# Summing the weighted weight rows with ScalarE and adding DMAs, and moving the group mean and ScalarE's splits of G in the prologue

## What was changed

ScalarE multiplies the raw rows by their columns in place, once their splits are done. DMAs issued by GpSimd that add into their destination then sum the four chunks: the even and the odd ones, then the two sums. `first_full` of chunks 2 and 3 goes from VectorE to ScalarE. The group mean's matmul stands inside the last step of G, the weight vectors' matmuls inside the last step of U, and the group variance's directly behind G. ScalarE's splits of G stand between the splits of the second weight pair. The diff, cut to its core:

```diff
         w_hi, w_lo = ([t[:, w, :, :] for w in range(2)] for t in (p_hi, p_lo))
-        weighted = [run_max, all_max, run_sum]
-        chunk = all_sum
+
+        weighted = [raw[0][:, 2 * CT - 2, :], raw[0][:, 2 * CT - 1, :], raw[1][:, 2 * CT - 1, :]]
         later_full = stage[:, :, :].rearrange("p m n -> p (m n)").rearrange("p (k n) -> p k n", k=CT)
...
             def weight_vector(v, dst):
-                pe.wait_ge(s_weighted[v], CT)
+                pe.wait_ge(s_rows_sum[v // 2], DMA)
                 for i in range(CT):
...
                 nc.tensor.matmul(ps_var, avg[:, :], spread[:, :], start=True, stop=True).then_inc(s_var, 1)
-            def product_step(w, k, dst):
+            def product_step(w, k, dst, between=None):
                 pe.wait_ge(s_wlo[w], k + 1)
...
                         pe.wait_ge(s_prod_lo[0], 1)
+                    if i == 2 and between:
+                        between()
                     a = three(dst(i), w_hi[w][:, 2 * k, cs], w_lo[w][:, 2 * k, cs], w_hi[w][:, 2 * k + 1, :],
                               w_lo[w][:, 2 * k + 1, :], k == 0, k == CT - 1)
                     if k == CT - 1:
                         a.then_inc(s_prod[w], 1)
+            def first_mean():
+                pe.wait_ge(s_avg, DMA)
+                group_mean(0)
+
+            def first_vectors():
+
+                pe.wait_ge(s_norm, 5)
+                pe.wait_ge(s_ones, 1)
+                weight_vector(0, ps_kd)
+                weight_vector(1, ps_tb)
+
             for k in range(CT):
-                product_step(0, k, lambda i: ring[:, i, :])
-            pe.wait_ge(s_avg, DMA)
-            group_mean(0)
-            product_step(1, 0, lambda i: bank(i - CT))
+                product_step(0, k, lambda i: ring[:, i, :], first_mean if k == CT - 1 else None)
             group_var(0)
-            for k in range(1, CT):
-                product_step(1, k, lambda i: bank(i - CT))
-
-            pe.wait_ge(s_norm, 5)
-            pe.wait_ge(s_ones, 1)
-            weight_vector(0, ps_kd)
-            weight_vector(1, ps_tb)
+            for k in range(CT):
+                product_step(1, k, lambda i: bank(i - CT), first_vectors if k == CT - 1 else None)
             def t_units(b):
...
                                      scale=h_scale[:, k:k + 1]).then_inc(s_hf, 1)
+            def weighted_rows(w, sides, k):
+                act.wait_ge(s_wlo[w], k + 1)
+                for side, bias in sides:
+                    rows = raw[w][:, 2 * k + side, :]
+                    nc.scalar.activation(rows, rows, ACT.Identity,
+                                         scale=col[:, bias + k:bias + k + 1]).then_inc(s_rows[w], 1)
+
+            def first_full(k):
+
+                act.wait_ge(s_rows_sum[0], DMA)
+                if k == CT - 1:
+                    act.wait_ge(s_vec, 2)
+                nc.scalar.activation(h_full(0)[:, k, :], xs[:, 0, k, :], ACT.Identity, bias=h_bias[:, k:k + 1],
+                                     scale=h_scale[:, k:k + 1]).then_inc(s_first[k], 1)
+
             for k in range(CT):
                 weight_part(0, k)
-            for k in range(CT):
-                weight_part(1, k)
+            act.wait_ge(s_col, DMA)
+            for k in (0, 2, 1, 3):
+                weighted_rows(0, ((0, BQ), (1, BK)), k)
+            weight_part(1, 0)
+            weight_part(1, 1)
             for i in range(CT):
                 product_part(0, i, g_hi, ring[:, i, :])
+            weight_part(1, 2)
             act.wait_ge(s_norm, NORM)
-            for k in range(CT):
-                h_part(0, k)
+            h_part(0, 0)
+            h_part(0, 1)
+            weight_part(1, 3)
+            h_part(0, 2)
+            h_part(0, 3)
+            first_full(2)
+            first_full(3)
+            for k in (0, 2, 1, 3):
+                weighted_rows(1, ((1, BV),), k)
             for i in range(CT):
...
                     if b == 0:
-                        act.wait_ge(s_weighted[2], CT)
+                        act.wait_ge(s_vec, 3)
                 nc.scalar.activation(stage[:, m, :], bank(u), ACT.Identity,
...
             nc.gpsimd.tensor_tensor(rstd[:, :], minus_half[:, :], minus_half[:, :], ALU.add).then_inc(s_warm, 1)
-            def weighted_rows(v, w, side, bias, k):
-                pool.wait_ge(s_w[w][k], 2 * DMA)
-                rows, by = raw[w][:, 2 * k + side, :], col[:, bias + k:bias + k + 1].to_broadcast([P, C])
-                if k == 0:
-                    nc.gpsimd.tensor_tensor(weighted[v][:, :], rows, by, ALU.mult).then_inc(s_weighted[v], 1)
-                else:
-                    pool.wait_ge(s_weighted[v], k)
-                    nc.gpsimd.tensor_tensor(chunk[:, :], rows, by, ALU.mult).then_inc(s_chunk[v], 1)
-                    pool.wait_ge(s_chunk[v], k)
-                    nc.gpsimd.tensor_tensor(weighted[v][:, :], weighted[v][:, :], chunk[:, :],
-                                            ALU.add).then_inc(s_weighted[v], 1)
+            def rows(w, k):
+
+                return raw[w][:, 2 * k + w:2 * k + 2, :]
+
+            def add_rows(w):
+
+                sides = 2 - w
+                pool.wait_ge(s_rows[w], 2 * sides)
+                nc.gpsimd.dma_start(rows(w, 2), rows(w, 0), accum_op=ALU.add).then_inc(s_even[w], DMA)
+                pool.wait_ge(s_rows[w], 4 * sides)
+                nc.gpsimd.dma_start(rows(w, 3), rows(w, 1), accum_op=ALU.add).then_inc(s_odd[w], DMA)
+
+            def sum_rows(w):
+                pool.wait_ge(s_even[w], DMA)
+                pool.wait_ge(s_odd[w], DMA)
+                nc.gpsimd.dma_start(rows(w, 3), rows(w, 2), accum_op=ALU.add).then_inc(s_rows_sum[w], DMA)
             def inverse_deviation(n):
...
                 nc.gpsimd.tensor_tensor(rstd[:, :], veps[:, :], minus_half[:, :], ALU.pow).then_inc(s_rstd, 1)
-            pool.wait_ge(s_col, DMA)
-            for k in range(CT):
-                weighted_rows(1, 0, 1, BK, k)
+            add_rows(0)
             inverse_deviation(0)
-            for k in range(CT):
-                weighted_rows(2, 1, 1, BV, k)
+            sum_rows(0)
+            add_rows(1)
+            sum_rows(1)
             def key_dot_all(b):
...
                                         ALU.subtract).then_inc(s_wlo[w], 1)
-            def weighted_rows(k):
-                rows, by = raw[0][:, 2 * k, :], col[:, BQ + k:BQ + k + 1]
-                if k == 0:
-                    a = nc.vector.tensor_scalar(weighted[0][:, :], rows, by, None, ALU.mult)
-                else:
-                    dve.wait_ge(s_weighted[0], k)
-                    a = nc.vector.scalar_tensor_tensor(weighted[0][:, :], rows, by, weighted[0][:, :], ALU.mult,
-                                                       ALU.add)
-                a.then_inc(s_weighted[0], 1)
-
             def product_rest(w, i, dst_lo, dst_hi, src):
...
             def h_rest(n, k):
-                dve.wait_ge(s_hf, n * CT + k + 1)
+                if n == 0:
+                    dve.wait_ge(s_first[k], 1)
+                else:
+                    dve.wait_ge(s_hf, (n - 1) * CT + k + 1)
                 dve.wait_ge(s_hhi, n * CT + k + 1)
...
             def first_full(k):
-                if k == 0:
-
-                    dve.wait_ge(s_wlo[0], CT)
-                    dve.wait_ge(s_weighted[0], CT)
-                    dve.wait_ge(s_weighted[1], CT)
-                    dve.wait_ge(s_norm, NORM)
+
+                dve.wait_ge(s_even[0], DMA)
+                dve.wait_ge(s_odd[0], DMA)
+                dve.wait_ge(s_norm, NORM)
                 nc.vector.tensor_scalar(h_full(0)[:, k, :], xs[:, 0, k, :], h_scale[:, k:k + 1], h_bias[:, k:k + 1],
-                                        ALU.mult, ALU.add).then_inc(s_hf, 1)
+                                        ALU.mult, ALU.add).then_inc(s_first[k], 1)
             for k in range(CT):
                 weight_rest(0, k)
-                weighted_rows(k)
             for q in range(CT * NB):
                 stats_part(0, q)
             stats_close(0)
             weight_rest(1, 0)
             about_mean(0)
+            variance(0)
             product_rest(0, 0, g_lo, g_hi, ring[:, 0, :])
             weight_rest(1, 1)
-            variance(0)
-            weight_rest(1, 2)
-            weight_rest(1, 3)
             affine(0)
             first_full(0)
+            weight_rest(1, 2)
             first_full(1)
             h_rest(0, 0)
-            first_full(2)
+            weight_rest(1, 3)
             h_rest(0, 1)
-            first_full(3)
+            for i in range(1, CT):
+                product_rest(0, i, g_lo, g_hi, ring[:, i, :])
             h_rest(0, 2)
             h_rest(0, 3)
-            for i in range(1, CT):
-                product_rest(0, i, g_lo, g_hi, ring[:, i, :])
             dve.wait_ge(s_vec, 2)
```

(8 more changed lines are left out.)

## The program it belongs to

```python
h = group_norm(x, gn_w, gn_b)                    # x: (16, 512, 32, 32), 32 groups
hf = h.reshape(Bx, Cx, N)                        # N = 1024
qkv = jnp.einsum('oc,bcn->bon', qkv_w, hf) + qkv_b[None, :, None]
q, k, v = jnp.split(qkv, 3, axis=1)
q = q.transpose(0, 2, 1)
v = v.transpose(0, 2, 1)
attn = jnp.einsum('bnc,bcm->bnm', q, k) * scale
attn = jax.nn.softmax(attn, axis=-1)
o = jnp.einsum('bnm,bmc->bnc', attn, v)
o = o.transpose(0, 2, 1)
o = jnp.einsum('oc,bcn->bon', out_w, o) + out_b[None, :, None]
return x + o.reshape(Bx, Cx, Hx, Wx)
```

## Where the time went without the edit

| | us |
|---|---|
| median of 3 runs (2143.25 to 2144.91) | 2144.46 |
| the profiled execution | 2143.81 |
| its span in the trace | 2141.3 |
| PE busy in the span | 2119.0 (99%) |
| DVE busy | 1394.7 (65%) |
| ACT busy | 791.7 (37%) |
| POOL busy | 291.3 (14%) |

### Profiler output for the unedited kernel

The page is one execution under the profiler, slowest core; times in us unless marked ns, Lnnn a source line. Parts: engine busy times, 40 slices in busy tenths (PEclk is TensorE's granted clock), DMA queues, the critical chain, the costliest instruction groups (busy, mean ns, idle before and its releaser), DMA issues.

```text
span 2141.3 us, 23159 instructions
## 1 busy us (share of the span) xinstructions
PE 2119.0 (99%) x9340; PEld 1753.9 (82%) x9340; DVE 1394.7 (65%) x1891; ACT 791.7 (37%) x1165; POOL 291.3 (14%) x117
## 2 busy tenths in 40 slices
PE   6999999999999999999999999999999999999999
PEld 5888888888888888888888888888888888888887
DVE  8584775837658485674856758477583866848555
ACT  3351524416144261433515234152442614326141
POOL 4111110201112011110111101111020111101110
PEclk9999999999999999999999999999999999999999
DMA  3101020010200102001010100102001020010001
GB/s 121 41 16 64 2 79 2 21 59 2 79 2 30 50 1 79 2 35 46 11 69 2 68 12 21 59 2 79 2 20 60 2 79 2 34 47 6 35 1 39
DMA packets 47770, 73.79 MB, mean 34 GB/s; under 512 B 20304, under 2 KB 21040, under 8 KB 47664
## 3 DMA queue, kind: packets, MB, share of 16 engines
q1 hardware_dynamic: 47664, 72.32, 9.7%
HBM read 38.32 MB, written 33.98 MB: 34 GB/s over the span
## 4 chain that ended last, share of the span: by engine, by line
PE 98%; DVE 1%; issue 0%; DMA 0%; SPq 0%; ACT 0%; DVEq 0%
PE ring L192 33%; PE ring L193 33%; PE ring L194 33%; DVE p_lo L488 0%; DVE stats L510 0%; DMA xs<-wq 0%; DVE xs L574 0%; DVE run_max L497 0%; DVE g_lo L503 0%; DVE h_lo L543 0%; SPq L148 0%; ACT p_hi L326 0%; DVE h_bias L538 0%; DVE h_scale L534 0%; PE small L216 0%
## 5 line engine op out<-in xcount | busy, mean ns | idle before, releaser
L192 PE MATMUL ring<-h_hi,tv_hi 128*128 128x512 f32 x1024 | 398.5, 389 | 0.0
L194 PE MATMUL ring<-h_hi,tv_lo 128*128 128x512 f32 x1024 | 398.4, 389 | 0.0
L193 PE MATMUL ring<-h_lo,tv_hi 128*128 128x512 f32 x1024 | 398.3, 389 | 0.0
L192 PE MATMUL ring<-p_hi,tv_hi 128*128 128x512 f32 x1024 | 398.3, 389 | 0.0
L193 PE MATMUL ring<-p_lo,tv_hi 128*128 128x512 f32 x1024 | 398.3, 389 | 0.0
L194 PE MATMUL ring<-p_hi,tv_lo 128*128 128x512 f32 x1024 | 398.3, 389 | 0.0
L386 ACT ACTIVATE tv_hi<-ring,t_bias 128x512 fp32r<-128x512 f32 x128 | 88.3, 690 | 674.5 <-PE ring L194 674.5
L365 ACT ACTIVATE stage<-ring,keybias 128x512 f32<-128x512 f32 x256 | 173.3, 683 | 271.8 <-PE ring L194 262.4
L370 ACT ACTIVATE stage<-stage 128x512 f32<-128x512 f32 x256 | 161.5, 631 | 208.9 <-DVE stage L636 208.9
L615 DVE SCALAR_TENSOR_TENSOR tv_lo<-ring,t_bias,tv_hi 128x512 fp32r<-128x512 f32 x128 | 95.8, 750 | 202.9 <-ACT tv_hi L386 202.9
L631 DVE TENSOR_TENSOR run_max<-run_max,stage 128x512 f32<-128x512 f32 x192 | 131.8, 686 | 144.1 <-ACT stage L365 140.9
(11 more groups left out here) (104 smaller groups left out, 2931.3 us busy)
## 6 DMA issues: line engine op xcount, KB each, us to landing
xs<-x_in SPq DMA_DIRECT2D x64, 512.0 KB, 5.8
out<-xs SPq DMA_DIRECT2D x128, 256.0 KB, 2.0
xs<-wk SPq DMA_DIRECT2D x4, 256.0 KB, 3.8
xs<-wq SPq DMA_DIRECT2D x4, 256.0 KB, 4.4
stage<-wv SPq DMA_DIRECT2D x4, 256.0 KB, 8.4
stage<-wo_t SPq DMA_DIRECT2D x4, 256.0 KB, 9.0
stats_d<-stats SPq DMA_DIRECT2D x15, 24.0 KB, 2.5
of_group<-stats_d SPq DMA_DIRECT2D x15, 24.0 KB, 1.7
```

The lines of the kernel that those rows point to most:

```text
L192: nc.tensor.matmul(ps_out, st_hi, m_hi, start=first, stop=False)
L193: nc.tensor.matmul(ps_out, st_hi, m_lo, start=False, stop=False)
L194: return nc.tensor.matmul(ps_out, st_lo, m_hi, start=False, stop=last)
```

## A guess before measuring

VectorE bounds the prologue, and TensorE never waits from T on. T starting near 35 us gains 10 us, the faster matmul start 0.5 to 1 us, taking 2144 us to 2134 us, range 2131 to 2140.

## Timing with the edit

The kernel needs nearly the same time, 0.44% less.

The changed kernel takes 2135.9 us (median of 6 runs, 2134.65 to 2136.72), against 2144.95 us before (6 runs): a ratio of 0.9956, 95% interval 0.9946 to 0.9967. The profiled execution took 2135.79 us, with a span of 2132.8 us, 8.5 us less than before.

What follows compares the result with a forecast made beforehand.

Steps and rivals of the forecast that it cites:

- VectorE's chain: Prologue, ahead of T: statistics end some 4 us earlier, and `h_scale` comes at about 23 us instead of 28.9.
- T's start: End of the prologue: U ends near 32 us, 3 us for DMA sums and ScalarE's longer program, T starts near 35 us.
- the orders: TensorE's prologue: the group mean in G's last step costs no wait, and U follows G almost without a gap; not priced separately.
- I expect no wait behind it: Behind T: U's rows and the key dot have all of T's 22 us to finish, so no wait.
- the clock: T's first matmuls, 0.43 us apart instead of 0.24 for nearly 4 us: about half that loss may go, 0.5 to 1 us.
- The rival: Prologue: slow adding DMAs, 8 us a sum, hold h's last chunk and second-pair loads past 45 us; 2149 us; chance of slower 0.04.

## Afterwards

### Why the prediction was right, and where it missed

**Main cause.** The gain comes from taking GpSimd's elementwise work out of the prologue, where it lengthened VectorE's instructions. With GpSimd's weighting left out of the kernel before, and nothing else moved, the kernel took 2135.26 us, against 2135.9 us for the whole change and 2144.95 us before. Beside GpSimd's multiplications and additions a 128x1024 rest took 2.06 to 2.31 us, a weighting step 1.52 us and a full chunk of h 1.6 us; without them 1.22, 0.74 and 0.8 us. Ahead of T, the first unit of image 0, this adds up to 9.6 us of VectorE's time. VectorE was the bottleneck of the prologue before, and TensorE never waits for anything once the prologue is done, so this shortens the span.

The rest of the change nearly cancels. With GpSimd's weighting left out alone T started at 36.80 us; with VectorE's weighting and two full chunks moved too, in the new orders and without the first pair's sums, at 33.05 us; with these sums, as in the change, at 35.05 us. So T started 1.75 us earlier than with GpSimd's weighting left out, and at full pace, where that kernel lost 2.4 us to a slow start; the new wait behind T and the slow stretch after it take 3.6 us back.

This agrees with the Trainium skill, page SBUF — State Buffer, section SBUF: two separate sides: GpSimd shares a port pair with VectorE instructions that read two inputs from SBUF or run in a 2-port mode, as an exclusive lock, not a split of bandwidth. By it the loser waits a whole instruction; a rest's 1.22 us and a GpSimd step's 1.04 us make an estimated 2.26 us, near the 2.31 us seen. `h_scale`, of only 128x4 elements, took 1.00 us beside GpSimd and 0.15 us without. The statistics, with one input, took 0.67 us each beside GpSimd and 0.68 us without. The full chunks of h have one input too and were lengthened; whether they run in a 2-port mode no trace shows.

**Right: VectorE's chain.** The prediction had the statistics some 4 us earlier and `h_scale` at about 23 us. The statistics ended 4.6 us earlier and `h_scale` started at 21.9 us instead of 28.9.

**Right: T's start.** It put T near 35 us, from a floor of 32 us, U's end without any delay, and 3 us for the adding DMAs and ScalarE's longer program. T started at 35.05 us. With the first pair's sums left out it started at 33.05 us and the kernel took 2133.13 us, so the DMAs cost 2 us at T's start, through VectorE's 3.0 us wait ahead of its first full chunk of h; the other 1 us above the floor was not priced by a run. U did follow G without a gap, but held a 1.8 us wait inside, and ended as T started and not near 32 us.

**Right by luck: the orders.** The prediction credited moving the group mean and never priced ScalarE's splits of G. The orders alone, with the weighting left on VectorE and GpSimd, gave nothing (2143.81 us). But the new weighting alone, in the orders of before, gave nothing either (2143.99 us): the adding DMAs delay the second pair's last chunk from about 20.5 to 25.5 us, and ScalarE's splits of G stood behind it. Putting back only ScalarE's order in the changed kernel took it to 2139.95 us. The new order is not a gain of its own: on ScalarE it keeps the DMAs' delay off the path, which is worth 4 us. Another 4 us come from TensorE's and VectorE's orders: with the orders of before on all three engines VectorE's last rest of h waited 3.0 us for ScalarE's full chunk, with G's rests behind it, and TensorE waited 4.5 us ahead of T.

**Wrong: "I expect no wait behind it".** The prediction said that the key dots had all of T's 22 us to finish. TensorE waited 1.9 us ahead of the first scores, and its matmuls then started 0.43 us apart instead of 0.23, 1.7 us more. GpSimd spends about 5.9 us ahead of its first all-reduce. Before, this lay from 39.2 to 45.0 us and cost nothing, as GpSimd then still waited 6.8 us for VectorE's key dots:

```profile
44.99 0.40 POOL L461 PARTITION_ALL_REDUCE bqk<-bb_sum  x1 [5.76 <-issue]
52.22 6.14 POOL L447 PARTITION_ALL_REDUCE xs<-xs  x1 [6.82 <-DVE xs L552]
```

The change puts it behind the second pair's last adding DMA, from 42.9 to 48.9 us, so the key bias ended at 58.2 us, with VectorE's rests of T behind it, and the scores needed those at 57.8 us. With the small bias all-reduce moved ahead of those DMAs the wait was gone and the kernel took 2132.11 us, 3.8 us less. The trace of before showed the 5.8 us stretch on GpSimd, hidden; the prediction has no term for it.

**Off in size: the clock.** The prediction gave T's slow start back by half, 0.5 to 1 us. All of it went, 1.9 us, as TensorE no longer idled for 8.7 us ahead of T: in all five kernels in which T followed U without a wait it started at full pace, and in the three in which it waited 2.3, 4.5 or 8.7 us it started slowly. But 1.7 us came back behind the new wait. The two nearly cancel, so the new wait of 1.9 us is about what the time came out above the predicted 2134 us.

**The rival.** Two DMA stages in sequence at 8 us a sum were to end past 45 us and hold T. The price was right for the first stage: from issue to landing its two sums took 8.3 and 9.0 us. The end was not, even at that price: the first sum was issued at 13.9 us, so 16 us would end near 30 us, and the prediction names no start that gives 45 us. The two sums of the first stage overlapped and landed by 25.3 us, the last one, alone, took 4.5 us, and all three had landed by 30.4 us.

### What to carry to other kernels

Before moving elementwise work between engines, compare the same instruction's duration with and without GpSimd at work: if it doubles, GpSimd's work is not free, though GpSimd is off the path. When adding DMAs are put beside loads, look for what stands in program order behind those loads. When the path ahead gets shorter, recheck every idle stretch of the engines off the path: a fixed cost that was covered can end up as the last wait.

### What the runs showed of the hardware

**Adding DMAs run at about half the pace of loads.** After, the DMA view from 36 to 50 us, where only the second pair's sums run (moved in each fortieth, 0.35 us):

```profile
GB/s 0 0 0 0 0 18 205 193 193 140 123 193 187 199 47 0 0 0 0 0 0 123 199 187 193 47 0 0 0 0 0 0 0 0 0 0 0 0 0 0
```

About 190 GB/s, while the loads of the kernel before moved 380 to 430 GB/s from 8.5 to 18.7 us. The Trainium skill, page DMA: Bandwidth & Descriptors, section Anatomy of one DMA — SWDGE (gpsimd) path, fits a GpSimd-issued DMA at 2.0 us plus bytes over 436e3 per us; by it 512 KB would be an estimated 3.2 us, and the adding one that ran alone took 4.5 us, 1.3 us more.

**GpSimd's first all-reduce is preceded by 5.8 to 6.1 us in every kernel**, wherever it stands, with no releaser shown; a second one, even behind DMAs, has no such stretch. What it does in that time the trace doesn't say.

**TensorE's clock.** The matmuls started 0.43 us apart, at a granted clock of 0.50 to 0.51 (the lower of the two levels, 1.2 and 2.4 GHz), right after waits of 8.7 us (before), 5.3 us (ScalarE's old order), 2.9 us (inside U, the new orders alone) and 2.3 us (GpSimd's weighting left out). In the changed kernel the slow stretch began only 1.2 us after the 1.9 us wait ahead of the scores, at a granted clock of 0.50 from 61.8 us. After waits inside U of 1.8 us (the changed kernel) and 2.4 us (the new orders alone) the granted clock stayed at 1.00. The waits of 8.7, 2.3 and 1.9 us came behind 0.9 to 1.8 us of 128x1 matmuls, the others behind full ones. A short wait can therefore cost as much again, or nothing.
